# A fused modulated projection and three-layer feed-forward kernel: loads in seven transfers on two queues, projection ahead of the variance passes, wider folds, one square root

## The diff under test

The twelve loads become seven: weight, condition and scales in one transfer, then x of the second entry, k1 in two transfers and k2 on SyncE's queue; x of the first entry and all of k0 on ScalarE's queue, issued ahead of the load of ScalarE's function table. The first projection tile of the first entry runs ahead of all variance passes, and the other projections follow them. The variance sums of both output halves lie in one bank, and one square root reads both. A fold takes two tiles (512 columns) instead of one; the first is placed ahead of VectorE's demodulation steps, the second between them and the split of the projections. 30 instead of 22 warm-up multiplications precede the wait for the weight.

```diff
 ROWS = B * SEQ
 KD, KH = D // P, HID // P
 BANKS = 8
-WAKE = 22, 4
+WAKE = 30, 4
 WIDE = P
 SPLIT_M = 2
-K0_LOADS, K1_LOADS = 2, 4
-
-COND, SCALES = D, D + KD * B
-FIRST = SCALES + 3
-SMALL = FIRST + (KD - 1) * D
+K1_LOADS = 2
+
+COND = KD * D
+SCALES = COND + KD * B
+SMALL = SCALES + 3
 PIECES = [(0, 0, ROWS), (1, 0, SEQ), (1, SEQ, ROWS)]
-def build(nc, w0, w1, x00, x01, x1, k0, k1, k2, out):
+def build(nc, small, x0, x1, k0, k1, k2, out):
     fp32, fp32r, u8, bf16 = mybir.dt.float32, mybir.dt.float32r, mybir.dt.uint8, mybir.dt.bfloat16
     ALU = mybir.AluOpType
     ACT = mybir.ActivationFunctionType
...
         def var_bank(m):
-            return bank[KD * m][:, 0:WIDE]
-
-        def of_tile(t, m):
-            return t[:, m * B:(m + 1) * B]
+            return bank[0][:, m * WIDE:(m + 1) * WIDE]
+
+        var_sums = bank[0][:, 0:KD * WIDE].rearrange("p (m w) -> p m w", m=KD)[:, :, 0:B]
+
+        def by_tile(t):
+            return t.rearrange("p (m b) -> p m b", m=KD)
         def cols(b):
             return slice(b * SEQ, (b + 1) * SEQ)
...
         @block.sync
         def _(sp):
-            sp.dma_start(small_sb[:, 0:FIRST], w0).then_inc(w_in[0], 16)
-            sp.dma_start(x_sb[:, 0, 0], x00).then_inc(x0_in[0], 16)
-            sp.dma_start(small_sb[:, FIRST:SMALL], w1).then_inc(w_in[1], 16)
-            sp.dma_start(x_sb[:, 0, 1], x01).then_inc(x0_in[1], 16)
-            sp.dma_start(x_sb[:, 1], x1).then_inc(x1_in, 16)
-            n = KH // K0_LOADS
-            for i in range(K0_LOADS):
-                sp.dma_start(k0_sb[:, i * n:(i + 1) * n], k0[i]).then_inc(k0_in[i], 16)
+            sp.dma_start(small_sb[:], small).then_inc(w_in, 16)
+            sp.dma_start(x_sb[:, 1], x1).then_inc(x_in[1], 16)
             n = KH // K1_LOADS
             for i in range(K1_LOADS):
                 sp.dma_start(k1_sb[:, i * n:(i + 1) * n], k1[i]).then_inc(k1_in[i], 16)
...
         @block.scalar
         def _(act):
+            act.dma_start(x_sb[:, 0], x0).then_inc(x_in[0], 16)
+            act.dma_start(k0_sb[:], k0).then_inc(k0_in, 16)
             act.activation(root[:, 0:1], idle[:, 0:1], ACT.Sqrt).then_inc(root_table, 1)
+            act.wait_ge(w_in, 16)
             for kt in range(KD):
-                act.wait_ge(w_in[kt], 16)
                 act.activation(w2[:, kt], w(kt), ACT.Square).then_inc(w2_made, 1)
             act.wait_ge(eps_made, 1)
             act.wait_ge(root_table, 1)
-            for m in range(KD):
-                act.wait_ge(var_summed, m + 1)
-                act.activation(of_tile(root, m), var_bank(m)[:, 0:B], ACT.Sqrt, bias=eps[:]).then_inc(root_made, 1)
+            act.wait_ge(var_summed, 1)
+            act.activation(by_tile(root), var_sums, ACT.Sqrt, bias=eps[:]).then_inc(root_made, 1)
             act.wait_ge(demod_made, 1)
...
         @block.vector
         def _(dve):
-            dve.wait_ge(w_in[0], 16)
+            dve.wait_ge(w_in, 16)
             def modulate(b, kt):
                 dve.tensor_scalar(w_mod[:, b, kt], w(kt), cond(b, kt), MOD_SCALE,
...
             dve.scalar_tensor_tensor(ys2[:], small_sb[:, COND:SCALES], MOD_SCALE ** 2, small_sb[:, COND:SCALES],
                                      ALU.mult, ALU.mult).then_inc(ys2_made, 1)
             modulate(0, 0)
+            modulate(0, 1)
             modulate(1, 0)
-            dve.wait_ge(w_in[1], 16)
-            modulate(0, 1)
             modulate(1, 1)
-            dve.wait_ge(root_made, KD)
+            def fold(m):
+
+                dve.tensor_tensor(wt0[:, m:m + 2], k0_sb[:, m:m + 2, 0], k0_sb[:, m:m + 2, 1],
+                                  ALU.subtract).then_inc(wt0_made, 2)
+
+            dve.wait_ge(k0_in, 16)
+            fold(0)
+
+            dve.wait_ge(root_made, 1)
             dve.reciprocal(rough[:], root[:]).then_inc(demod_steps, 1)
-            for m in range(KD):
-                dve.tensor_scalar(of_tile(var, m), var_bank(m)[:, 0:B], EPS, None, ALU.add).then_inc(var_made, 1)
+            dve.tensor_scalar(by_tile(var), var_sums, EPS, None, ALU.add).then_inc(var_made, 1)
             dve.wait_ge(demod_steps, 1)
-            dve.wait_ge(var_made, KD)
+            dve.wait_ge(var_made, 1)
             dve.wait_ge(gain_steps, 4)
             dve.scalar_tensor_tensor(step_a[:], rough[:], -0.5, var[:], ALU.mult, ALU.mult).then_inc(demod_steps, 1)
             dve.tensor_scalar(rough_gain[:], rough[:], gain[:], None, ALU.mult).then_inc(demod_steps, 1)
...
             dve.wait_ge(demod_steps, 4)
             dve.scalar_tensor_tensor(demod[:], step_b[:], 1.5, rough_gain[:], ALU.add, ALU.mult).then_inc(demod_made, 1)
-            def fold(m):
-
-                if m % (KH // K0_LOADS) == 0:
-                    dve.wait_ge(k0_in[m // (KH // K0_LOADS)], 16)
-                dve.tensor_tensor(wt0[:, m], k0_sb[:, m, 0], k0_sb[:, m, 1], ALU.subtract).then_inc(wt0_made, 1)
-
             def split_proj(b):
                 for m in range(KD):
...
                                              demod[:, m * B + b:m * B + b + 1], h0[0][:, m, cols(b)].bitcast(fp32),
                                              ALU.mult, ALU.subtract).then_inc(h0_split, 1)
-            fold(0)
-            fold(1)
+            fold(2)
             dve.wait_ge(demod_made, 1)
             split_proj(0)
             split_proj(1)
-            for m in range(SPLIT_M, KH):
+            for m in range(4, KH, 2):
                 fold(m)
...
             for i in range(WAKE[0]):
                 pe.matmul(bank[1][:, 0:P], idle, idle, start=True, stop=True)
-            pe.wait_ge(w_in[0], 16)
+            pe.wait_ge(w_in, 16)
             for i in range(WAKE[1]):
                 pe.matmul(bank[1][:, 0:P], idle, idle, start=True, stop=True)
...
                 ys2_wide = ys2[:, None, kt * B:(kt + 1) * B].broadcast_to([P, WIDE // B, B])
                 for m in range(KD):
                     mm = pe.matmul(var_bank(m), w2[:, kt, m * P:(m + 1) * P], ys2_wide,
-                                   start=(kt == 0), stop=(kt == KD - 1))
-                    if kt == KD - 1:
-                        mm.then_inc(var_summed, 1)
+                                   start=(kt == 0 and m == 0), stop=(kt == KD - 1), skip_group_check=True)
+                if kt == KD - 1:
+                    mm.then_inc(var_summed, 1)
             pe.wait_ge(ys2_made, 1)
-            variance(0)
-            for kt in range(KD):
-                pe.wait_ge(x0_in[kt], 16)
-                pe.wait_ge(w_mod_made[0], kt + 1)
+            for b in range(B):
+                pe.wait_ge(x_in[b], 16)
                 for m in range(KD):
-                    mm = project(0, m, kt)
-                    if kt == KD - 1:
-                        mm.then_inc(proj_done, 1)
-                if kt + 1 < KD:
-                    variance(kt + 1)
-            pe.wait_ge(x1_in, 16)
-            pe.wait_ge(w_mod_made[1], KD)
-            for m in range(KD):
-                for kt in range(KD):
-                    mm = project(1, m, kt)
-                mm.then_inc(proj_done, 1)
+                    for kt in range(KD):
+                        if m == 0:
+                            pe.wait_ge(w_mod_made[b], kt + 1)
+                        mm = project(b, m, kt)
+                    mm.then_inc(proj_done, 1)
+                    if b == 0 and m == 0:
+                        for kt in range(KD):
+                            variance(kt)
```

More of the change, by code:

```diff
@@ L61, in w @@
         def w(kt):
-            a = FIRST + (kt - 1) * D if kt else 0
-            return small_sb[:, a:a + D]
+            return small_sb[:, kt * D:(kt + 1) * D]
         def cond(b, kt):
@@ L113, in by_batch @@
             return t.rearrange("p (b s) -> p b s", b=B)
-        w_in, k2_in = [sem(f"w_in{kt}") for kt in range(KD)], sem("k2_in")
-        x0_in, x1_in = [sem(f"x0_in{kt}") for kt in range(KD)], sem("x1_in")
-        k0_in = [sem(f"k0_in{i}") for i in range(K0_LOADS)]
+        w_in, k2_in = sem("w_in"), sem("k2_in")
+        x_in = [sem(f"x_in{b}") for b in range(B)]
+        k0_in = sem("k0_in")
         k1_in = [sem(f"k1_in{i}") for i in range(K1_LOADS)]
@@ L162, in _ @@
             pool.memset(eps[:], EPS).then_inc(eps_made, 1)
-            pool.wait_ge(w_in[0], 16)
+            pool.wait_ge(w_in, 16)
             pool.tensor_scalar(twice_positive[:], s1, 0.0, 2.0, ALU.is_ge, ALU.mult).then_inc(gain_steps, 1)
@@ L396 @@
     scales = np.broadcast_to(scales, (P, 3))
-    k0 = np.asarray(L0_ffn_k0).reshape(2, KD, P, K0_LOADS, KH // K0_LOADS, P).transpose(3, 2, 4, 0, 1, 5)
+    k0 = np.asarray(L0_ffn_k0).reshape(2, KD, P, KH, P).transpose(2, 3, 0, 1, 4)
     k1 = np.asarray(L0_ffn_k1).reshape(KH, P, K1_LOADS, KH // K1_LOADS, P).transpose(2, 1, 3, 0, 4)
     k2 = np.asarray(L0_ffn_k2).reshape(KH, P, D).transpose(1, 0, 2)
-    cores = [{"w0": np.concatenate([weight[:, :D], conds[c], scales], axis=1), "w1": weight[:, D:],
```

(3 more changed lines are left out.)

## The program it belongs to

```python
# x: (16, 256, 256), y = cond: (16, 256), weight: (256, 256); k0: (512, 1024), k1: (1024, 1024), k2: (1024, 256) of booleans
ys = y * (1.0 / sqrt(256))
d = rsqrt(einsum('bi,io->bo', ys * ys, weight * weight) + 1e-8)
h = einsum('bsi,io->bso', x * ys[:, None, :], weight) * d[:, None, :]
sign = lambda k: where(k, 1.0, -1.0)
h = s0 * (concatenate([h, -h], axis=-1) @ sign(k0))
h = s1 * ((relu(h) * 2) @ sign(k1))
h = s2 * ((relu(h) * 2) @ sign(k2))
return x + h
```

## The kernel as it stood

| what | us |
|---|---|
| median of 3 runs (lowest, highest) | 59.62 (58.74, 60.46) |
| the profiled execution: its own time | 59.15 |
| the profiled execution: span on the slowest core (all cores 56.3 to 57.4) | 57.4 |
| busy PE, DVE, ACT, POOL | 52.7, 20.0, 14.0, 14.3 |
| start of the first fold (line 254), after a wait for k0 | 9.13 |
| end of the chain that ended last: line 356 on PE, without a gap | 12.46 to 54.69 |

### Its profile

How to read it: one execution, slowest core, us unless ns; L and a number is a source line. 1 busy time by engine, 2 the same in 40 slices (tenths; PEclk the granted TensorE clock), 3 DMA queues, 4 the chain that set the end, 5 groups by cost and what they waited for, 6 DMA issues and landing times.

```text
span 57.4 us, 674 instructions; the slowest of 8 cores (56.3 to 57.4 us)
## 1 busy us (share of the span) xinstructions
PE 52.7 (92%) x266; PEld 44.2 (77%) x266; DVE 20.0 (35%) x43; ACT 14.0 (24%) x26; POOL 14.3 (25%) x20
## 2 busy tenths in 40 slices
PE   4995799989999999999999999999999999999910
PEld 4992586968888888888888888888888888899900
DVE  0042346999999703104022040120401304051130
ACT  4522346156567104021040120401304003000000
POOL 1071000399999999400000000000000000000000
PEclk9999999999999999999999999999999999999999
DMA  0755999970000000000000000000000000003402
GB/s 0 181 99 100 330 186 273 373 276 14 0 11 0 0 0 0 0 0 0 0 0 0 0 0 0 0 0 0 0 0 11 0 0 0 0 0 112 149 14 91
DMA packets 2290, 3.18 MB, mean 55 GB/s; under 512 B 240, under 2 KB 1264, under 8 KB 2288
## 3 DMA queue, kind: packets, MB, share of 16 engines
q1 hardware_dynamic: 2288, 3.15, 19.5%
HBM read 2.63 MB, written 0.52 MB: 55 GB/s over the span
## 4 chain that ended last, share of the span: by engine, by line
PE 74%; DMA 11%; DVE 6%; SPq 4%; issue 1%
PE bank L356 74%; DMA k_sb<-in_k_dram 11%; DVE h_lo L260 3%; DVE wt L254 2%; DVE y_sb L291 1%; SPq L143 1%; SPq L142 1%; SPq L141 1%; SPq L140 1%; SPq L139 1%
## 5 line engine op out<-in xcount | busy, mean ns | idle before, releaser
L356 PE MATMUL bank<-h_hi,wt 128*128 128x512 f32 (+1 forms) x100 | 23.8, 373 | 0.3 <-DVE wt L254 0.3
L356 PE MATMUL bank<-h_lo,wt 128*128 128x512 f32 (+1 forms) x100 | 23.7, 372 | 0.0
L356 PEld LDWEIGHTS bank<-h_hi,wt 128*128 128x128 f32 x100 | 17.8, 188 | 3.7 <-DVE wt L254 0.5
L356 PEld LDWEIGHTS bank<-h_lo,wt 128*128 128x128 f32 x100 | 17.8, 188 | 3.3
L279 DVE SCALAR_TENSOR_TENSOR h_lo<-bank,h_hi 128x512 fp32r<-128x512 f32 x8 | 5.5, 692 | 23.3 <-ACT h_hi L215 23.3
L179 POOL TENSOR_SCALAR wt<-k_sb,twice_sign,minus_sign 128x1024 fp32r<-128x1024 uint8 x8 | 10.8, 1366 | 6.4 <-DMA k_sb<-in_k_dram 6.4
L215 ACT ACTIVATE h_hi<-bank 128x512 fp32r<-128x512 f32 x8 | 4.8, 598 | 24.2 <-PE bank L356 24.2
L212 ACT ACTIVATE h_hi<-bank 128x512 fp32r<-128x512 f32 x8 | 4.7, 599 | 3.9 <-PE bank L356 2.0
L275 DVE SCALAR_TENSOR_TENSOR h_lo<-bank,h_hi 128x512 fp32r<-128x512 f32 x8 | 4.9, 676 | 0.0
L254 DVE TENSOR_TENSOR wt<-k_sb 128x256 fp32r<-128x256 uint8 x8 | 4.3, 596 | 1.2 <-DMA k_sb<-in_k_dram 1.2
L304 PE MATMUL bank<-x_sb,w_mod 128*128 128x256 f32 x16 | 3.9, 386 | 0.2 <-DMA x_sb<-in_x_dram 0.2
(11 more groups left out here) (27 smaller groups left out, 11.4 us busy)
## 6 DMA issues: line engine op xcount, KB each, us to landing
k_sb<-in_k_dram SPq DMA_DIRECT2D x7, 256.0 KB, 7.0
x_sb<-in_x_dram SPq DMA_DIRECT2D x2, 128.0 KB, 3.4
x_sb<-in_x_dram SPq DMA_DIRECT2D x1, 256.0 KB, 5.0
out_dram<-y_sb SPq DMA_DIRECT2D x1, 256.0 KB, 2.2
out_dram<-y_sb SPq DMA_DIRECT2D x2, 128.0 KB, 1.8
small_sb<-in_w_dram SPq DMA_DIRECT2D x1, 131.5 KB, 2.1
small_sb<-in_w_dram SPq DMA_DIRECT2D x1, 128.0 KB, 3.8
```

The source lines that it names most:

```text
L356: mm = pe.matmul(sums, weights[kt], h[part][:, kt, a:z], start=(part == 0 and kt == 0), stop=(part == 1 and kt == kts - 1))
```

## Measured

The kernel now needs 7.5% more time.

| | before | changed |
|---|---|---|
| median of 4 runs (lowest, highest), us | 59.68 (58.74, 60.46) | 63.77 (63.37, 64.32) |
| ratio, 95% interval | | 1.0753 (1.0517 to 1.0988) |
| profiled execution: own time | 59.15 | 63.37 |
| profiled execution: span, all cores | 56.3 to 57.4 | 57.7 to 61.6 |

A forecast was written before the change was run, and what follows sets the result against it. TensorE was taken to bound the kernel from the first projection on: landing 4.2 us, wake passes 0.63, projection about 4.8 to 10.2, first layer 2.0, so the stream begins at 12.2 instead of 12.46. Forecast 59.3 us, range 58.2 to 60.6.

The forecast's parts named there:

- What bounds the kernel: TensorE from the first projection to the end; behind 12.46 us nothing changes, so the start of the 512-column stream counts.
- The landing of the weight at 4.2 us: First load, 264 KB beside 256 KB of x on two queues: estimated to land at 4.2 us with longer rows.
- That two queues bring transfers sooner: Loads: weight and x side by side on two queues, estimated landing 4.2 us; no separate gain was given.
- the sum: TensorE before the stream: landing 4.2, wake passes 0.63, projection from 4.8 to 10.2, first layer 2.0, stream at 12.2 us.
- a block of 5.4 us: TensorE's projection passes (3.9 us) and variance passes (1.5), which can't start before the weight is there.
- The microsecond of slack in the demodulation: The single square root is off the path, since demodulation has about 1 us of slack there.
- What was to come back: First layer on TensorE about 2.0 us instead of 2.49, and the 0.26 us wait for a fold goes.
- The prediction's strongest counter-argument: Loads: shared engines, weight and x at 5.5 or k0 after 9; stream 1.3 us later, 60.9 us; over 2% slower 0.20.

## Afterwards

### Why the prediction was wrong

The main cause is the second queue. It puts x of the first entry, and k0 behind it, beside the weight, and on half of the cores the weight then lands at 6.36 to 7.36 us, not at 4.3. TensorE has nothing else to do until then; on the slowest core it is idle for 3.5 us, its granted clock falls to 0.50, and the stream of 512-column passes begins at 16.81 instead of 12.46 us. With all seven transfers on one queue and nothing else undone, the kernel took 60.36 us instead of 63.77, and the weight landed by 4.61 us on every core.

- **What bounds the kernel** was right: TensorE from the first projection on, and the start of the 512-column stream decides. The stream itself is unchanged, 42.1 us against 42.2.
- **The landing of the weight at 4.2 us, from which the prediction added up the start of the stream, is the step that failed.** It was a single number for a chip of eight cores whose slowest sets the time. Cores 0, 2, 5 and 6 had the weight (259.5 KB, where the prediction says 264) at 4.24 to 4.42 us, as forecast; the other four 2 to 3 us later. The terms forecast for landing, warm-up, projection and first layer, 4.2, 0.6, 5.4 and 2.0 us, became 7.4, 0.6, 5.8 and 3.0 on the slowest core and 6.8, 0.6, 7.0 and 2.3 on core 7, whose span is 0.2 us shorter. The profile before had the warning: the second half of the weight, 128 KB, took 3.8 us to land (its row is below), and the rate fell to 100 GB/s in two slices. The estimate took this for an effect of short rows that longer rows would cure. In the changed kernel's slowest core the rate still falls, to 96 GB/s between 5 and 6 us, and on each late core the weight came after that stretch. The late cores were also slow from the start: in the second of 40 slices, from about 1.5 to 3 us, they moved 73 to 114 GB/s, the others 151 to 202.

```profile
small_sb<-in_w_dram SPq DMA_DIRECT2D x1, 128.0 KB, 3.8
```

- **That two queues bring transfers sooner** was the unspoken premise of that step, and it did not hold. The Trainium skill, "Trainium Kernel Development and Optimization", Key Constraints, says that transfers issued from several engines run on the same 16 DMA engines and interleave, and that issuing from several saves only the sequencer's issue time. This case's traces agree: with x alone on the second queue the weight landed at 4.06 to 6.11 us and the kernel took 62.84 us (ratio 1.0664, 1.0603 to 1.0725), with one queue at 3.27 to 4.61. Nor did the last load, k2, land sooner: by 14.31 us with two queues, by 13.46 with one.
- **The clock was missing from the sum.** The sum moved the projection as a block of 5.4 us to wherever the weight landed. But the block has no fixed length: behind a long wait it can run at the low clock. With the changed loads in the old order (63.24 us, 62.17 at the lowest) two cores got the weight at 6.0 and 6.1 us; the one that kept its clock began the stream at 13.04, the one whose clock fell to 0.50 at 15.52. Twenty more warm-up passes in that kernel, which shorten the idle stretch and let the clock rise earlier but do not bring the weight sooner (4.25 to 6.89 us), brought it to 60.54 and 60.60 us (ratio 1.0255, 1.0222 to 1.0287). So of the 3.9 us that the loads cost there (3.5 by the lowest runs), the clock took 2.7 (1.6 by the lowest runs), and the rest, 1.2 to 1.9 us, is the lateness itself. In the changed order the same passes gave back between nothing and 1.9 us. A late weight isn't needed for it: with one queue, a core whose weight came at 3.55 us still took 2.04 us for its first four projection passes instead of 1.10.
- **The microsecond of slack in the demodulation** was wrong too. The prediction put the demodulation factor off the path. The first fold now stands ahead of it on VectorE and waits for all of k0, which landed at 8.5 to 11.5 us. Even on the four cores with an early weight TensorE waited 0.40 to 0.85 us for the first activations, and the stream began at 12.95 to 13.40, not at 12.2. This isn't cured by moving the fold behind the demodulation: with one queue that gave 60.24 instead of 60.36 us, because the first layer then waits for the fold itself. By the traces the larger transfer of k0 is the limit there (landed at 8.2 to 9.9 us, its first half before at 7.8 to 9.1); no run split it again, so this is argued and not shown.
- **What was to come back**, a first layer of 2.0 us instead of 2.49 and no wait for a fold ahead of the stream, came smaller: on core 0, with an early weight, the first layer took 2.28 us (10.67 to 12.95), and the wait is gone.
- **The prediction's strongest counter-argument** named the mechanism, two queues sharing the engines and k0 late ahead of the demodulation, and priced it at 60.9 us: with a landing at 5.5 for one at 7.36, and no term for the clock. It was given as the unlikely case, and is what happened, at a higher price.

The order by itself isn't free either: with the loads of before it took 62.84 us (61.60 at the lowest). There TensorE waited 0.64 to 1.66 us for the second half of the weight or of x, a time that the old order filled with other work, and on the slowest core the passes behind that wait were long (1.92 us for eight variance passes, 1.05 on another core).

### What to carry to other kernels

Put what the first compute instruction needs first and alone on the wire; a second queue beside it added competition here and no bandwidth, and what counts is the last core to be served, not the typical one. When loads are merged, ask which work ran between the pieces: TensorE's wait can cost twice, once in itself and once at the lower clock behind it. Read the clock from the length of equal passes as well as from its record. Before moving an operation ahead of a short dependent chain on an in-order engine, look up when that operation's input lands.

### What the runs showed of the hardware that was not expected

- One core of each consecutively numbered pair got the weight late: cores 1, 3, 4, 7 with the changed kernel, 1, 3, 4, 6 with the loads alone, 0, 2, 5, 6 with the loads alone and 20 more warm-up passes, 1, 2, 4, 7 with x alone on the second queue. The Trainium skill, "HBM Reference", Specifications, says that the two cores of a pair share the bandwidth of one memory domain; the pattern fits, but no run here was made with one core of a pair idle.
- The rate of transfers sags once, early, on all cores of both kernels. In the changed kernel the microsecond from 5 to 6 us moved 96 GB/s on core 1 and 53 on core 0; before, the slices from 2.9 to 5.7 us moved 99 and 100 on the slowest core. The cause is open.
- A VectorE step on 4 columns (rough_gain) took 1.03 us on core 1 instead of 0.22 on the other seven: it began at 11.95, while GpSimd's first conversion ran (from 11.75, 1.19 us). The fold behind it, beside the next conversions, took 1.53 us against a usual 0.69, and the first layer 3.02 us there against 2.28 on core 7. The Trainium skill, "SBUF — State Buffer", says in "SBUF: two separate sides" that GpSimd and certain VectorE operations (those in a two-port mode, or with two inputs in SBUF) share a port pair as an exclusive lock, held for a whole instruction. The trace agrees: the step ended at 12.98, the conversion at 12.94.
- By the length of the passes, the clock can be low where its record reads 1.00: on core 7 of the changed kernel eight variance passes took 1.92 us, against 1.91 at a recorded 0.50 on core 3 and 1.05 or 1.06 on the cores with an early weight.
